# Mask stage of a conditioned two-layer block: other order of the first four chunks, x split by batch, high parts of four k first

### What is the reference?

```python
def _L0_cond_ref(hidden_states, W, b, coeff, mask):
    output = jnp.einsum('bsi,oi->bso', hidden_states, W) + b
    sign = (2 * mask - 1).astype(hidden_states.dtype)
    diff = jnp.einsum('bsi,bio->bso', hidden_states, sign)
    return output + diff * coeff[:, None, None]
...
x = x + _L0_cond_ref(x, L0_cond_W, L0_cond_b, condB_coeff, mask_Bx4096x4096_ik1)
x = x + _L1_cond_ref(x, L1_cond_W_gate, L1_cond_W_up, L1_cond_W_down, ...)
return x
```

### Which lines change?

The second and the third chunk change places, so that the first four chunks are output tiles 0 and 1 of batch 0, then tiles 0 and 1 of batch 1. The x tiles of these two batches are loaded and split in pieces of 256 columns, batch 0 first; the loads of W tile 1 and of the third mask are issued earlier. In every chunk the high matrix of four k is multiplied (with high and low x) before the low matrix of the same four k; TensorE waits for the high part at the chunk's start and for the low part after the first eight matmuls. Waits and counters follow the new order.

```diff
--- before.py
+++ after.py
@@ -222,6 +222,7 @@
     at, done, slot_of, entry = plan.index, plan.done, plan.slot, plan.entry
     tiles1 = plan.first_tiles
     chunks = [(s, o, 2 * h + b) for s, o, h in tiles1 for b in range(2)]
+    chunks[1], chunks[2] = chunks[2], chunks[1]
     x1_at = {t: q for q, t in enumerate(tiles1)}
 
     x1_d = nc.dram_tensor("x1_scratch", (BLOCKS, HT, HALVES, P, N), f32, kind="Internal").ap()
@@ -342,6 +343,7 @@
         coeff_in, ident_in, late_in, idx_in = sem("coeff_in"), sem("ident_in"), sem("late_in"), sem("idx_in")
         coeffs_ready = sem("coeffs_ready")
         x0_loaded, x_loaded = sems("x0_loaded", 2 * HT), sems("x_loaded", XIN_RING)
+        xa_loaded = sems("xa_loaded", HT)
         xh_ready, xl_ready = sem("xh_ready"), sem("xl_ready")
         w_loaded, w_ident = sems("w_loaded", W_RING), sem("w_ident")
         m_loaded = sems("m_loaded", M_RING)
@@ -503,6 +505,18 @@
 
             return [sum(1 for t in tiles1 if t[0] <= s and x1_at[t] % X1_RING == i) for i in range(X1_RING)]
 
+        def tile_of_chunk(m):
+
+            return m % 2 if m < 4 else m // 2
+
+        def last_chunk(q):
+
+            return 2 if q == 0 else 2 * q + 1
+
+        def x_count(j):
+
+            return HT + j + 1
+
         last_s = done["s", len(chunks) - 1]
         first_half_end = len(chunks) // 2 - 1
 
@@ -524,6 +538,10 @@
 
         @block.sync
         def _(sp):
+            def half_x_dma(k, b):
+                cols, loaded = slice(b * S, (b + 1) * S), (xa_loaded, x0_loaded)[b][k]
+                sp.dma_start(x_first[:, k, cols], x[0, 0, k, :, cols]).then_inc(loaded, 16)
+
             def x_dma(j):
                 s, h, k = j // (2 * HT), j // HT % 2, j % HT
                 if j < 2 * HT:
@@ -531,7 +549,7 @@
                     return
                 n = j - 2 * HT
                 if n >= XIN_RING:
-                    sp.wait_ge(xl_ready, j - XIN_RING + 1)
+                    sp.wait_ge(xl_ready, x_count(j - XIN_RING))
                 sp.dma_start(x_in[:, n % XIN_RING, :], x[s, h, k, :, :]).then_inc(x_loaded[n % XIN_RING], 16)
 
             def mask_dma(m):
@@ -542,7 +560,7 @@
 
             def w_dma(q):
                 if q >= W_RING:
-                    sp.wait_ge(m_ready, 2 * (q - W_RING) + 2)
+                    sp.wait_ge(m_ready, last_chunk(q - W_RING) + 1)
                 sp.dma_start(w_in[:, q % W_RING, :], w0[tiles1[q][1], :, :]).then_inc(w_loaded[q % W_RING], 16)
 
             def weight_dma(g, name):
@@ -589,17 +607,19 @@
             mask_dma(0)
             w_dma(0)
             sp.dma_start(ident_sb[:, :], ident).then_inc(ident_in, 16)
-            for j in range(4):
-                x_dma(j)
+            for k in range(HT // 2):
+                half_x_dma(k, 0)
             mask_dma(1)
-            for j in range(4, HT):
-                x_dma(j)
+            w_dma(1)
+            for k in range(HT // 2, HT):
+                half_x_dma(k, 0)
+            mask_dma(2)
+            for k in range(HT):
+                half_x_dma(k, 1)
+            mask_dma(3)
             sp.dma_start(bias_sb[:, :], bias).then_inc(late_in, 16)
             sp.dma_start(own_sb[:, :], own).then_inc(late_in, 16)
             sp.dma_start(pick[:, :], pick_rows).then_inc(late_in, 16)
-            w_dma(1)
-            mask_dma(2)
-            mask_dma(3)
             x_dma(HT)
             w_dma(2)
             mask_dma(4)
@@ -731,7 +751,7 @@
                 pool.dma_start(x1_d[s, o, h, :, :], x1_out[:, q % X1_RING, :]).then_inc(x1_stored[q % X1_RING], 16)
                 if q == A_GU_AT:
                     adapter = adapters(0)
-                    pool.wait_ge(xl_ready, BLOCKS * 2 * HT)
+                    pool.wait_ge(xl_ready, x_count(BLOCKS * 2 * HT - 1))
                     load_a_gu(adapter)
 
             pool.wait_ge(pe_done, last_s)
@@ -833,6 +853,11 @@
                     act.wait_ge(pe_done, done["s", m - S_RING])
                 copy(m_hi[:, m % S_RING, :], m_raw[:, m % M_RING, :]).then_inc(m_hi_ready, 1)
 
+            def half_x_hi(k, b):
+                cols = slice(b * S, (b + 1) * S)
+                act.wait_ge((xa_loaded, x0_loaded)[b][k], 16)
+                copy(xs[0][:, 2 * k, cols], x_first[:, k, cols]).then_inc(xh_ready, 1)
+
             def x_hi(j):
                 s, h, k = j // (2 * HT), j // HT % 2, j % HT
                 if s == 0:
@@ -841,14 +866,14 @@
                 else:
                     n = j - 2 * HT
                     if n == 0:
-                        act.wait_ge(xl_ready, 2 * HT)
+                        act.wait_ge(xl_ready, x_count(2 * HT - 1))
                     act.wait_ge(x_loaded[n % XIN_RING], 16 * (n // XIN_RING + 1))
                     src = x_in[:, n % XIN_RING, :]
                 copy(xs[s][:, 2 * k, h * N:(h + 1) * N], src).then_inc(xh_ready, 1)
 
             def finish_x1(q):
                 s, o, h = tiles1[q]
-                act.wait_ge(pe_done, done["s", 2 * q + 1])
+                act.wait_ge(pe_done, done["s", last_chunk(q)])
                 if q >= X1_RING:
                     act.wait_ge(x1_stored[q % X1_RING], 16 * (q // X1_RING))
                 nc.scalar.activation(x1_out[:, q % X1_RING, :], ps[q % S_BANKS][:, :], ACT.Identity, bias=bias_sb[:, o:o + 1]
@@ -1089,20 +1114,22 @@
             for k in range(HT):
                 if k == HT // 2:
                     sign(1)
-                x_hi(k)
-                if k == 0:
+                half_x_hi(k, 0)
+                if k == 2:
                     matrix_hi(0)
-                if k == HT // 2 + 1:
-                    matrix_hi(1)
-            for m in (2, 3):
-                sign(m)
-            for m in (2, 3):
-                matrix_hi(m)
+            matrix_hi(1)
+            sign(2)
+            for k in range(HT):
+                half_x_hi(k, 1)
+                if k == 2:
+                    matrix_hi(2)
+            sign(3)
+            matrix_hi(3)
             sign(4)
             act.wait_ge(late_in, 16 * 3)
             for m in range(len(chunks)):
-                if m % 2:
-                    finish_x1(m // 2)
+                if m > 1 and m == last_chunk(tile_of_chunk(m)):
+                    finish_x1(tile_of_chunk(m))
                 if m + 5 < len(chunks):
                     sign(m + 5)
                 if m + 4 < len(chunks):
@@ -1184,8 +1211,9 @@
 
             def form_matrix(m):
                 s, o, b = chunks[m]
-                q, slot = m // 2, m // 2 % W_RING
-                if m % 2 == 0:
+                q = tile_of_chunk(m)
+                slot = q % W_RING
+                if b % 2 == 0:
                     dve.wait_ge(w_loaded[slot], 16 * (q // W_RING + 1))
                     tile = w_in[:, slot, o * P:(o + 1) * P]
                     add(tile, tile, ident_sb[:, :]).then_inc(w_ident, 1)
@@ -1197,9 +1225,14 @@
                 dve.wait_ge(m_hi_ready, m + 1)
                 sub(m_lo[:, m % S_RING, :], m_raw[:, m % M_RING, :], m_hi[:, m % S_RING, :]).then_inc(m_lo_ready, 1)
 
+            def half_x_lo(k, b):
+                cols = slice(b * S, (b + 1) * S)
+                dve.wait_ge(xh_ready, b * HT + k + 1)
+                sub(xs[0][:, 2 * k + 1, cols], x_first[:, k, cols], xs[0][:, 2 * k, cols]).then_inc(xl_ready, 1)
+
             def x_lo(j):
                 s, h, k = j // (2 * HT), j // HT % 2, j % HT
-                dve.wait_ge(xh_ready, j + 1)
+                dve.wait_ge(xh_ready, x_count(j))
                 src = x_first[:, j, :] if s == 0 else x_in[:, (j - 2 * HT) % XIN_RING, :]
                 cols = slice(h * N, (h + 1) * N)
                 sub(xs[s][:, 2 * k + 1, cols], src, xs[s][:, 2 * k, cols]).then_inc(xl_ready, 1)
@@ -1469,15 +1502,17 @@
             for k in range(HT):
                 if k == HT // 2:
                     form_matrix(1)
-                x_lo(k)
-                if k == 0:
+                half_x_lo(k, 0)
+                if k == 2:
                     matrix_lo(0)
-                if k == HT // 2 + 1:
-                    matrix_lo(1)
-            for m in (2, 3):
-                form_matrix(m)
-            for m in (2, 3):
-                matrix_lo(m)
+            matrix_lo(1)
+            form_matrix(2)
+            for k in range(HT):
+                half_x_lo(k, 1)
+                if k == 2:
+                    matrix_lo(2)
+            form_matrix(3)
+            matrix_lo(3)
             form_matrix(4)
             dve.wait_ge(late_in, 16 * 3)
             for m in range(len(chunks)):
@@ -1567,19 +1602,26 @@
 
             def stage0(m):
                 s, o, b = chunks[m]
-                q, slot = m // 2, m % S_RING
-                if m % 2 == 0 and q >= S_BANKS:
+                q, slot, c = tile_of_chunk(m), m % S_RING, b % 2
+                if c == 0 and q >= S_BANKS:
                     pe.wait_ge(x1_made, q - S_BANKS + 1)
-                pe.wait_ge(m_lo_ready, m + 1)
-                mm_to = mm_on if m % 2 else mm_new
```

(25 more changed lines are left out.)

### What does the profiler show before the change?

The page is one execution under the profiler, slowest core; times in us unless marked ns, Lnnn a source line. Parts: engine busy times, 40 slices in busy tenths (PEclk is TensorE's granted clock), DMA queues, the critical chain, the costliest instruction groups (busy, mean ns, idle before and its releaser), DMA issues. The chain is left out here.

```text
span 1555.2 us, 23459 instructions
## 1 busy us (share of the span) xinstructions
PE 1535.6 (99%) x7550; PEld 1299.8 (84%) x7550; DVE 1219.0 (78%) x2136; ACT 801.0 (52%) x1478; POOL 433.0 (28%) x836
## 2 busy tenths in 40 slices
PE   6999999999999999999999999999999999999999
PEld 6999987888888888888888878888888888888887
DVE  7999978777667677788888888677776666798886
ACT  8999856454444444443333475444444444443332
POOL 0000143333333333253410043333322223633200
PEclk9999999999999999999999999999999999999999
DMA  9999864444444444699593725444444445996653
GB/s 363 377 366 361 330 206 134 160 143 142 151 139 154 159 159 142 228 386 295 165 378 109 251 77 173 160 159 131 149 146 155 137 146 182 370 361 211 213 190 115
DMA packets 141961, 325.66 MB, mean 209 GB/s; under 512 B 22416, under 2 KB 50320, under 8 KB 141840
## 3 DMA queue, kind: packets, MB, share of 16 engines
q0 software_dynamic: 61216, 176.21, 33.8%
q1 hardware_dynamic: 76016, 139.57, 26.4%
q10 hardware_dynamic: 4608, 8.39, 1.5%
HBM read 233.51 MB, written 90.18 MB: 208 GB/s over the span
## 5 line engine op out<-in xcount | busy, mean ns | idle before, releaser
L1566 PE MATMUL ps<-op_b,hi 128*128 128x512 f32 x1616 | 499.2, 390 | 2.1 <-ACT u2c L821 1.5
L1177 DVE TENSOR_TENSOR lo<-raw,hi 128x512 fp32r<-128x512 f32 (+2 forms) x640 | 333.0, 530 | 122.2 <-ACT hi L821 120.3
L821 ACT ACTIVATE hi<-raw 128x512 fp32r<-128x512 f32 (+1 forms) x592 | 304.6, 519 | 224.1 <-PE ps L1566 176.6
L1566 PEld LDWEIGHTS ps<-op_b,hi 128*128 128x128 f32 x1616 | 302.8, 188 | 66.7 <-ACT u2c L821 3.0
L1566 PE MATMUL ps<-op_b,lo 128*128 128x512 f32 x808 | 315.2, 390 | 0.0
L1562 PE MATMUL ps<-op_b,hi 128*128 128x512 f32 x816 | 251.7, 390 | 0.0
L1566 PE MATMUL ps<-op_d,hi 128*128 128x512 f32 x800 | 247.5, 390 | 0.3
L656 POOL DMA_DIRECT2D operand_scratch<-ot x140 | 75.0, 537 | 529.1 <-DVE ot L1177 505.2
L1180 DVE TENSOR_TENSOR acc<-acc,ps 128x512 f32<-128x512 f32 x248 | 170.0, 685 | 48.2 <-PE ps L1566 42.8
L1562 PEld LDWEIGHTS ps<-op_b,hi 128*128 128x128 f32 x816 | 153.3, 188 | 30.7
L1566 PEld LDWEIGHTS ps<-op_b,lo 128*128 128x128 f32 x808 | 151.7, 188 | 29.1
(11 more groups left out here) (135 smaller groups left out, 2300.0 us busy)
## 6 DMA issues: line engine op xcount, KB each, us to landing
operand_scratch<-ot POOLq DMA_DIRECT2D x140, 512.0 KB, 3.8
op_d<-operand_scratch POOLq DMA_DIRECT2D x140, 512.0 KB, 11.3
raw<-in_wgu SPq DMA_DIRECT2D x168, 256.0 KB, 3.6
m_raw<-in_mask SPq DMA_DIRECT2D x64, 512.0 KB, 6.0
raw<-in_wd SPq DMA_DIRECT2D x160, 128.0 KB, 4.4
w_in<-in_w SPq DMA_DIRECT2D x32, 512.0 KB, 6.6
x_scratch<-x_out POOLq DMA_DIRECT2D x32, 256.0 KB, 5.1
acc<-x_scratch POOLq DMA_DIRECT2D x16, 512.0 KB, 9.2
```

What stands on the lines that cost most here:

```text
L821: return nc.scalar.activation(o, i, ACT.Copy)
L1177: return nc.vector.tensor_tensor(o, a, b, ALU.subtract)
L1566: return mm(dst, weight, v, start=False, stop=stop, skip_group_check=True)
```

### How fast was the old version?

| | us |
|---|---|
| median of 3 executions | 1556.52 |
| lowest and highest | 1556.45, 1556.62 |
| the profiled execution, its own time | 1556.97 |
| its span in the trace | 1555.2 |
| PE busy | 1535.6 (99%) |
| PE weight loads busy | 1299.8 (84%) |
| DVE busy | 1219.0 (78%) |
| ACT busy | 801.0 (52%) |
| POOL busy | 433.0 (28%) |

### What did the forecast say?

TensorE, 99% busy, was taken to bound the kernel, with producers some 4% faster, so 1.7 us gained by the fifth chunk would reach the end: 1556.5 - 1.7 = 1554.8 us, range 1552.4 to 1556.9.

### Faster or slower?

The kernel needs nearly the same time, 0.17% more.

| | before | after |
|---|---|---|
| median, us | 1556.53 (21 executions) | 1559.45 (21 executions) |
| lowest and highest | 1556.09, 1557.46 | 1557.88, 1560.69 |
| ratio to before | | 1.0017 (95% interval 1.0011 to 1.0023) |
| profiled execution, its own time | 1556.97 | 1558.20 |
| its span | 1555.2 | 1556.5 |

The change made the kernel slower by 2.9 us. The profiled execution of after is one of its shorter ones: 1.2 us longer than that of before. A second execution of the same kernel was profiled in the experiments (1559.57 us).

What follows compares the result with a forecast made beforehand.

Steps and rivals of the forecast that it cites:

- The first gain is about 1.2 us, from a start without the low part: Mask stage start: TensorE, waiting until 10.84 us for the first low matrix, could start about 1.2 us earlier without it.
- The earlier fast pitch: First 30 us: 256-column matmuls every 0.12 us instead of 0.21 us sooner than after 17.19 us; up to 3 us.
- VectorE's low part of the fifth matrix comes 0.5 to 1 us later: Begun at 26.08 us before; put 0.5 to 1 us later by extra instructions and handovers between VectorE and ScalarE.
- The fifth chunk ends near 30.0 us for 31.7: Mask stage: the fifth chunk ends near 30.0 us instead of 31.7, 1.7 us gained, not 6.
- Producers are some 4% faster than TensorE, so the gain is kept: After the fifth chunk: producers' 4% higher speed keeps the 1.7 us, hardly enlarged, and passes it to the end.
- The strongest way to the other side: ScalarE and VectorE wait on each other, pitch stays 0.21 us past the fourth chunk, fifth starts 1.5 us later; about 1558.0 us.
- Chances and range: Whole kernel: faster 0.23, within 0.2% 0.70, slower 0.07; range 1552.4 to 1556.9 us.

### Why was the prediction wrong?

The prediction was 1554.8 us: a gain of 1.7 us at the fifth chunk of the mask stage, kept to the end. Measured were 1559.45 us, 2.9 us above before.

**The main cause.** The gain was made and then lost at one tile. A chunk is the product of one batch with one matrix of 128 outputs; the 17th of the mask stage needs x tile 15, the eighth of the second half, and VectorE splits this tile behind the low part of the 19th matrix. Between 26 and 66 us VectorE and ScalarE are busy almost without a break (39.8 and 39.7 of 40 us, before the change), so the tile comes when their sequence lets it come, whatever TensorE did before. After the change TensorE waited for it 2.58 us from 64.2 us on, and left it later than before: VectorE delivered it 0.56 us later, and six matmuls (0.81 us) followed it instead of three (0.46 us). The next chunk started at 67.63 us for 66.71 us, and nothing later made up for these 0.92 us. With the tile split one turn (one pass of the producers' loop over the chunks) earlier the wait was 0.30 us and the median 1556.84 us; with it one turn later the wait was 5.17 us and the median 1563.46 us; with the gap filled by 20 matmuls of no use the next chunk still started at 67.63 us. The new prologue with the old order within a chunk took 1557.95 us, the old prologue with the high parts first 1556.77 us (before, beside both: 1556.61 us).

**The second part of the cause.** The gap itself costs time in part of the executions. In a second profiled execution of the changed kernel (1559.57 us) the granted clock was 0.63 from 66 to 68 us and 0.51 from 68 to 70 us, the lower of TensorE's two levels (1.2 of 2.4 GHz), right behind a gap of 2.57 us; TensorE issued 11 matmuls in 2 us for 19. That cost 1.3 us. In the first (1558.20 us) the clock stayed at 1.00 behind an equal gap. Eleven of 21 executions had a mean clock of 0.999, all of them above 1559.3 us; of the ten at 1.000 one took 1559.98 us and the others at most 1559.01 us. The mean alone proves little, as executions of the kernel before had 0.999 at 1556.4 us too. With the gap filled by matmuls, ten of ten executions had 1.000 and their spans stayed between 1556.2 and 1556.9 us, where the changed kernel's went from 1556.2 to 1559.0. (Their device times, median 1559.13 us, did not fall with the spans; why is not known.) So the fall of the clock is shown in the one trace, and that it makes up the rise of the median over the first profiled execution is argued from the spans. The Trainium skill, TensorE: Matmul & The Clock Gate, section "HAM oscillation — how this bites in real kernels", tells of a matmul kernel whose waits for loads let the array's clock fall again, so that the next work starts slowly; the second execution agrees, with 11 matmuls for 19 behind the wait.

**The sum.** Of the 2.9 us between the medians, 1.2 us lie between the two profiled executions (1556.97 and 1558.20 us: 0.9 us at tile 15, 0.3 us near 701 us), 1.25 us between the changed kernel's first profiled execution and its median, about what the clock cost in the second, and 0.4 us between the median before and its profiled execution, which was a longer one.

Point by point:

- "The first gain is about 1.2 us, from a start without the low part": right, 9.87 us for 10.84 us (1.0), and 9.61 us with the high parts first alone. It bought nothing by itself: the kernel with the high parts first alone took 1556.77 us for 1556.61.
- "The earlier fast pitch": right in kind. Eight matmuls took 0.96 us from 15.09 us on; before, the fast pitch began behind 22 us, after weight loads had waited 1.36 and 0.99 us for x at 14.8 and 17.2 us. The Trainium skill, TensorE: Matmul & The Clock Gate, section "Part 1: The HAM clock gate", says that the slow clock is the default state and that activity releases it; the trace agrees, as the fast pitch came earlier in the kernel whose TensorE started earlier (9.87 for 10.84 us) and whose weight loads waited at most 0.44 us at a time before that.
- "VectorE's low part of the fifth matrix comes 0.5 to 1 us later": right, 0.54 us between the two profiled executions. How much of it is the pieces and how much the arrival of the loads was not separated: in the kernel with the old prologue and the high parts first it began at 25.30 us, 0.8 us earlier than in the profiled execution before. Splitting the first eight x tiles took VectorE 5.8 us in 16 pieces for 5.2 us in 8 (sums of the durations in the timelines), ScalarE 5.7 us for 4.6.
- "The fifth chunk ends near 30.0 us for 31.7": right, the sixth began at 29.93 us for 31.80. (The starts at 23.17 and 26.04 us put the fifth chunk's start before at 28.9 us and not at 28.8, and its end at 31.8: the working was 0.1 us short.)
- "Producers are some 4% faster than TensorE, so the gain is kept": this is the step that failed. The rate was right, and it is no lead: between two x tiles before 66 us VectorE took 5.48 us (60.04 to 65.52 us) for the 5.76 us that TensorE took for two chunks (57.72 to 63.48 us), but it was still catching up, without idle time, and tile 15 was due just when it came. The 4% was read from idle time between 25 and 185 us, of which VectorE had 0.2 us between 26 and 66 us. The trace before showed the limit: TensorE's weight load waited 0.29 us for tile 15 at 66.25 us. Of the 1.9 us gained at 30 us, 1.6 us were left at the start of the 17th chunk (61.91 for 63.48 us) and ended in the wait. And the 0.54 us by which the producers were later, which the forecast only subtracted from the gain, went to the end in full.
- "The strongest way to the other side": another one came. TensorE did get its early run at the fast pitch; in part of the executions it lost the clock much later, behind a gap that its own head start had opened.
- Chances and range (1552.4 to 1556.9 us) followed from the failed step: no case was considered in which a head start costs time. The measured ratio, 1.0017, lies within the 0.2% that had the chance 0.70, but this is luck: the forecast meant a small gain, and two losses that it did not foresee happened to be small too.

What stays open: some 0.3 us more of the difference of the two spans (1.3 us, of which 0.92 at 67 us) arise behind the mask stage, near 701 us, where in the changed kernel weight loads wait 0.25 and 0.26 us for VectorE's sums. The kernel with tile 15 split one turn earlier loses 0.2 us there too, the one with the high parts first alone does not, so it comes with the new prologue and not with the gap; how is open. That the clock falls after the gap in one execution and not in the next is shown, but not what decides it. With the tile one turn later the profiled execution took 1561.92 us; the other three, at 1563.3 to 1563.7 us, have no trace.

### What carries over to other kernels?

A head start of the busiest engine is worth what it is at its last wait for a producer that has no idle time, not at the first; look for waits near zero on an engine that is "never idle" (here 0.29 us of one weight load), since each marks a deadline that an earlier arrival can't pass and that a later producer moves to the end. Take slack from the stretch before that deadline and not from the whole stage. When an edit lets TensorE run ahead into a new gap, count the gap's price in clock too, and move the item that ends the gap ahead in its producer's order before giving the producer more, smaller pieces. Here VectorE finished a matrix 4 us ahead of its use while the tile that was due waited behind it. Then look for the next such deadline: with tile 15 moved, a wait of 0.28 us at 111.5 us took half of the lead of 1 us, and the median (1556.84 us) came out no lower than before.

### What did the runs show of the hardware?

- A gap of 2.57 to 2.58 us in TensorE's work was followed by the clock's full level in one execution and by half of it, for the next 3 us or so, in another of the same kernel. Behind a gap of 5.17 us it was 0.50 from 70 to 72 us.
- A split copy or subtraction of 256 columns costs more than half of one of 512: ScalarE 1.14 us for three against 1.65 us for three (0.69), VectorE 1.09 against 1.89 us (0.58).
- The waits for the third and the sixth mask ended at 17.06 and 23.59 us in one execution and at 16.26 and 22.81 us in that of a kernel with the same order of loads, and the producers, which from 26 us on had next to no idle time, carried the difference of 0.8 us unchanged to tile 15 (65.52 and 64.72 us).
